# The second feed-forward chunk's first half moved ahead of the first chunk's second half, with both chunks dequantised in the last attention pair

**Profile.** One profiled execution on the slowest core, in us unless ns is written; L12 is line 12 of the kernel. 1 busy time (PEld: TensorE's weight loads), 2 busy tenths in 40 slices (PEclk: granted clock), 3 DMA queues, 4 the chain that ended last, 5 costly groups with the idle time before them and its releaser, 6 DMA issues.

```text
span 1113.2 us, 18771 instructions
## 1 busy us (share of the span) xinstructions
PE 1093.4 (98%) x6268; PEld 949.7 (85%) x6268; DVE 733.3 (66%) x1693; ACT 430.6 (39%) x1030; POOL 458.8 (41%) x329
## 2 busy tenths in 40 slices
PE   9999999999999999999999999999999988999998
PEld 7788878777989989999999899898898876888886
DVE  5745778996565665665566566666656686677775
ACT  4462332233443443443443444444343353222221
POOL 4554447884533534434434443443443321122121
PEclk9999999999999999999999999999999998999999
DMA  8433034543321321230231221221221121312312
GB/s 294 161 114 95 1 116 158 161 147 119 91 58 52 89 74 35 89 88 26 84 89 39 74 85 52 66 89 43 66 89 42 57 86 57 113 59 111 113 57 75
DMA packets 39242, 97.83 MB, mean 88 GB/s; under 512 B 5280, under 2 KB 7328, under 8 KB 39088
## 3 DMA queue, kind: packets, MB, share of 16 engines
q1 hardware_dynamic: 39008, 97.46, 27.2%
q10 hardware_dynamic: 208, 0.04, 0.0%
HBM read 78.61 MB, written 18.87 MB: 88 GB/s over the span
## 4 chain that ended last, share of the span: by engine, by line
PE 91%; DVE 5%; issue 2%; ACT 1%; POOL 0%; DMA 0%; DVEq 0%; POOLq 0%; ACTq 0%
PE psum L1442 25%; PE psum L1444 25%; PE psum L1443 25%; PE psum L1738 5%; PE psum L1670 5%; PE psum L1636 2%; DVE F L1242 2%; PE psum L1459 1%; PE psum L1466 1%; PE psum L1563 1%; DVE X L1146 1%; DVE X L1430 0%; DMA keys<-F 0%; PE psum L1515 0%; PE psum L1516 0%
## 5 line engine op out<-in xcount | busy, mean ns | idle before, releaser
L570 POOL TENSOR_TENSOR R<-RAW,R 128x1024 fp32r<-128x1024 f32 x48 | 115.0, 2410 | 185.6 <-ACT R L699 185.6
L1442 PE MATMUL psum<-R 128*128 128x512 f32 x464 | 187.8, 405 | 2.9 <-DVE X L1216 1.5
L1444 PE MATMUL psum<-R 128*128 128x512 f32 x464 | 181.5, 391 | 0.0
L1443 PE MATMUL psum<-R 128*128 128x512 f32 x464 | 181.3, 391 | 0.0
L699 ACT ACTIVATE R<-RAW 128x1024 fp32r<-128x1024 f32 (+3 forms) x123 | 100.5, 848 | 134.0 <-DVE RAW L1410 66.7
L1442 PE MATMUL psum<-R,cT 128*128 128x256 f32 x512 | 149.8, 293 | 0.0
L1444 PE MATMUL psum<-R,cT 128*128 128x256 f32 x512 | 144.6, 282 | 0.0
L1443 PE MATMUL psum<-R,cT 128*128 128x256 f32 x512 | 144.6, 282 | 0.0
L1315 DVE CUSTOM_DVE_ANT_0 RAW<-psum,RAW 128x128 f32<-128x128 f32 x256 | 59.2, 287 | 126.8 <-PE psum L1738 126.8
L664 POOL TENSOR_TENSOR RAW<-RAW 128x512 f32<-128x512 f32 x64 | 82.7, 1293 | 118.3 <-DVEq L1320 118.3
L915 ACT ACTIVATE RAW<-RAW,u_nmx 128x128 f32<-128x128 f32 x256 | 99.6, 392 | 26.9 <-DVE u_nmx L1319 26.9
(11 more groups left out here) (193 smaller groups left out, 2308.9 us busy)
## 6 DMA issues: line engine op xcount, KB each, us to landing
RAW<-in_weights SPq DMA_DIRECT2D x54, 512.0 KB, 4.3
kst<-keys SPq DMA_DIRECT2D x64, 256.0 KB, 2.7
keys<-F SPq DMA_DIRECT2D x44, 256.0 KB, 2.0
RAW<-in_words SPq DMA_DIRECT2D x11, 773.0 KB, 4.4
RAW<-in_scales SPq DMA_DIRECT2D x11, 768.0 KB, 5.7
keys<-kst SPq DMA_DIRECT2D x20, 256.0 KB, 2.2
kraw<-in_weights SPq DMA_DIRECT2D x10, 256.0 KB, 3.9
kraw<-in_weights SPq DMA_DIRECT2D x5, 512.0 KB, 4.8
```

What stands on the lines that cost most here:

```text
L570: pool.tensor_tensor(lo, raw, hi.bitcast(F32), ALU.subtract).then_inc(w_ready[part], 1)
L1442: pe.matmul(o, wh, mh, start=first, stop=False)
L1443: pe.matmul(o, wh, ml, start=False, stop=False)
L1444: return pe.matmul(o, wl, mh, start=False, stop=last)
```

**Starting point.**

| | before |
|---|---|
| median of three runs | 1115.11 us |
| profiled execution | 1115.47 us, span 1113.2 us |
| busy share of the span | TensorE 98%, VectorE 66%, GpSimd 41%, ScalarE 39% |
| end of the last pair and hand-over, 905 to 935 us | TensorE busy 23.3 of 30 us |
| granted TensorE clock | 1.00 for 855 to 912 us, 0.90 for 912 to 935 us, 0.94 for 935 to 955 us, 1.00 for 955 to 1100 us |
| chain that ended last | TensorE 91%, VectorE 5%, issue 2% |

**Task.**

```python
x = x + tanh(g_xattn[0]) * cross_attention(ctx, layernorm(x))
x = x + tanh(g_ffn[0]) * routed_low_rank_experts(layernorm(x))

# third block: 32 heads of 128, position bias, mask, output projection
y = rmsnorm(layernorm(x), ln_weight)
q, k, v = y @ w_q.T, ctx @ w_k.T, ctx @ w_v.T
attn = softmax(q @ k.T + position_bias, masked) @ v
x = x + tanh(g_xattn[1]) * (layernorm(x) + attn @ w_out.T)

# fourth block: 4-bit weights with one scale per 64, hidden width 1376
n = layernorm(x)
W1, W3, W2 = dequant(w1, s1), dequant(w3, s3), dequant(w2, s2)
x = x + tanh(g_ffn[1]) * ((silu(n @ W1.T) * (n @ W3.T)) @ W2.T)
```

**Change tried.**

- Chunk 0 gets weight buffers of its own (`f0_hi`, `f0_lo`, `fd0`, scales in `fs0`) in space that is free in the last pair, and chunk 1 takes the regular ones. Words and scales of both are loaded earlier. VectorE does the shift work (`nibbles`) of chunk 0 and chunk 1 in units 0 and 1 of the last pair, `scaled_0` in unit 0, and both parts of chunk 1's scaling in unit 3.
- TensorE's order after the last pair: all four second-head output tiles before the transposes of the first half of x (before, two of them stood behind); then both matrices of chunk 0 on the first half of x, W1 of chunk 1 on that half, the transposes of the second half of x, W3 of chunk 1, and then chunk 0's second half, chunk 0's output, chunk 1's second half and output. Chunks 2 to 10 loop as before.
- The output tiles of the drain use banks 1, 0, 7, 5 in place of 7, 5, 6, 0, so the first two wait for no bank.
- Statistics of x tiles 0 and 1 (`added_stats(8)`, `(9)`) are taken in unit 3 of the last pair and not after it.
- GpSimd does chunk 1's low parts between the two roots of the norm; ScalarE normalises the second half after those are done, and then does the first SiLU.
- Four input transposes early in the third block (tiles 4 to 7) are moved from within key pair 1 to its end and to key pair 2.

```diff
@@ -205,7 +205,7 @@
-            return 0 if i is PAIRS and k == 5 else 5 + place(i, k, first) % 3
+            return {2: 1, 3: 0, 4: 7, 5: 5}[k] if i is PAIRS else 5 + place(i, k, first) % 3
@@ -234,7 +234,8 @@
         f_hi, f_lo = R[:, 12288:12288 + CHUNK], R[:, 12288 + CHUNK:12288 + 2 * CHUNK]
-        h_hi, h_lo = R[:, 0:1024], R[:, 1024:2048]
+        f0_hi, f0_lo = R[:, 0:CHUNK], R[:, 2048:2048 + CHUNK]
+        h_hi, h_lo = R[:, 8192:9216], R[:, 9216:10240]
@@ -253,7 +254,9 @@
         fd = RAW2[:, 1024:1024 + CHUNK]
-        fd0 = XN[:, 4:7, :].rearrange("p b d -> p (b d)")
+        fd0 = R_F[:, 2048:2048 + CHUNK]
+        fd1 = XN[:, 4:7, :].rearrange("p b d -> p (b d)")
+        fs0 = RAW1[:, 2048:2048 + 2 * DC * P], F[:, 2048:2560]
         nw = RAW2[:, 3584:4096]
...
@@ -310,13 +313,15 @@
+        LN4 = LAST0 + 1
...
                 return (7, 2, 3, 4, 5, 6)[g % 6]
-            return (6, 7, 5, 4, 6, 7, 6, 7)[g - grp(LN3_T, 0)] if g <= LAST0 else (g + 4) % 8
+            return (6, 7, 5, 4, 6, 7, 6, 7)[g - grp(LN3_T, 0)] if g <= LAST0 else (2, 3, 6, 4, 5, 7, 6, 4)[g - LN4]
...
@@ -472,17 +475,21 @@
+            sp.wait_ge(w_ready[Q_MAIN], PAIRS)
+            sp.dma_start(fw, words[0]).then_inc(ld_words, 16)
+            sp.wait_ge(w_ready[V_ALL], PAIRS)
+            sp.dma_start(fs0[0], scales[0, :, 0:2 * DC * P]).then_inc(ld_scales_0, 16)
+            sp.dma_start(fs0[1], scales[0, :, 2 * DC * P:CHUNK]).then_inc(ld_scales_0, 16)
             sp.wait_ge(sc_done, PAIRS * 4 - 3)
...
-            sp.wait_ge(w_ready[Q_MAIN], PAIRS)
-            sp.dma_start(fw, words[0]).then_inc(ld_words, 16)
-            for k in (V_ALL, O_ALL):
-                sp.wait_ge(w_ready[k], PAIRS)
-            sp.dma_start(fs, scales[0]).then_inc(ld_scales, 16)
-            with sp.Fori(1, HC) as j:
+            sp.wait_ge(deq_s, 7)
+            sp.dma_start(fw, words[1]).then_inc(ld_words, 16)
+            sp.wait_ge(w_ready[O_ALL], PAIRS)
+            sp.dma_start(fs, scales[1]).then_inc(ld_scales, 16)
+            with sp.Fori(2, HC) as j:
                 sp.wait_ge(w_ready[O_ALL], PAIRS)
...
@@ -687,9 +694,11 @@
-            lows(0, fd0)
-            inverse_root(4)
-            with pool.Fori(1, HC) as j:
+            lows(0, fd0, f0_hi, f0_lo)
+            half_root(4, 0)
+            lows(1, fd1)
+            half_root(4, 1)
+            with pool.Fori(2, HC) as j:
                 lows(j)
...
@@ -902,10 +911,14 @@
                             q_main_high(i + 1)
+                        else:
+                            split_13(0, fd0, f0_hi)
+                            split_2(0, fd0, f0_hi)
                     if u in V_FILLS:
...
                     if u == 3 and last:
-                        split_13(0, fd0)
+                        split_13(1, fd1)
+                        split_2(1, fd1)
                     elif u == 3:
@@ -915,8 +928,6 @@
                     exped.then_inc(exp_s, 1)
-                    if u == 3 and last:
-                        split_2(0, fd0)
                     if u in V_FILLS and not (first and u == 0):
@@ -933,26 +944,37 @@
                 hi_T(LN4 + b, b, xT_hi)
-            act.wait_ge(f2_ready, 1)
+            act.preload_act_table(ACT.Silu)
+            def activated(j, t, done):
+                act.wait_ge(ab_done, done)
+                act.activation(hbuf[t], PS[hid_bank(t, 0)], ACT.Silu).then_inc(silu_s, 1)
+            def hidden_high(j, t):
+                for q in H_PARTS[t]:
+                    act.wait_ge(h_s, j * 3 + (q + 1))
+                    copy(h_hi[:, h_cols(q)], h_part(q)).then_inc(h_hi_s, 1)
+            act.wait_ge(f2_ready, 2)
             normalise(4, 1)
+            activated(0, 0, 1)
+            hidden_high(0, 0)
             for b in half(1):
                 hi_T(LN4 + b, b, xT_hi)
-            act.preload_act_table(ACT.Silu)
+            activated(0, 1, 5)
+            hidden_high(0, 1)
...
                 for t in range(2):
-                    act.wait_ge(ab_done, j * 4 + (2 * t + 1))
-                    act.activation(hbuf[t], PS[hid_bank(t, 0)], ACT.Silu).then_inc(silu_s, 1)
-                    for q in H_PARTS[t]:
-                        act.wait_ge(h_s, j * 3 + (q + 1))
-                        copy(h_hi[:, h_cols(q)], h_part(q)).then_inc(h_hi_s, 1)
+                    activated(j, t, j * 4 + (2 * t + 1))
+                    hidden_high(j, t)
                 if more:
...
-            with act.Fori(0, HC - 1) as j:
+            with act.Fori(1, HC - 1) as j:
                 chunk(j, True)
@@ -1193,9 +1215,15 @@
             def scaled(n, part, fd=fd):
-                dve.wait_ge(ld_scales, n * 16 + 16)
+                dve.wait_ge(ld_scales, n * 16)
                 dve.wait_ge(deq_s, n * 7 + 5)
...
+            def scaled_0():
+                dve.wait_ge(ld_scales_0, 32)
+                dve.wait_ge(deq_s, 5)
+                for part, scale in zip(W_PARTS, fs0):
+                    dve.tensor_tensor(fd0[:, part], fw[:, part], scale, ALU.mult).then_inc(deq_s, 1)
@@ -1253,12 +1281,12 @@
                 later_add(j, 1, out_free(0), kp_ps(j, KP_22), kp_u, 0)
+                if j == 2:
+                    for b in (6, 7):
+                        lo_T(grp(LN3_T, b), b, xT_hi, xT_lo)
                 later_add(j, 2, kp_u, kp_ps(j, KP_6), kp_u, 1)
...
                 later_add(j, 4, kp_out[1], kp_ps(j, KP_3), kp_out[1], 3)
-                if j == 1:
-                    for b in (4, 5):
-                        lo_T(grp(LN3_T, b), b, xT_hi, xT_lo)
                 later_add(j, 5, kp_u, kp_ps(j, KP_7), kp_u, 4)
@@ -1276,7 +1304,7 @@
                 if j == 1:
-                    for b in (6, 7):
+                    for b in (4, 5):
                         lo_T(grp(LN3_T, b), b, xT_hi, xT_lo)
@@ -1359,21 +1387,26 @@
                         query_sums(u)
-                    if u == 2 and last:
-                        nibbles(0)
                     if u == 3 and last:
-                        scaled(0, W_PARTS[0], fd0)
+                        for part in W_PARTS:
+                            scaled(1, part, fd1)
                     outs = [] if first and u == 1 else list(O_FILLS.get(u, []))
...
                         add_out(i, k, first)
+                    if u == 3 and last:
+                        added_stats(8)
                     maxima(u)
...
                         add_out(i, k, first)
+                    if u < 2 and last:
+                        nibbles(u)
+                    normed(u)
+                    if u == 0 and last:
+                        scaled_0()
                     if u == 3 and last:
-                        scaled(0, W_PARTS[1], fd0)
-                    normed(u)
+                        added_stats(9)
                     for k in outs[2:4]:
@@ -1381,8 +1414,6 @@
             pair(PAIRS - 1, last=True)
-            added_stats(8)
-            added_stats(9)
             added_stats(10)
@@ -1398,14 +1429,9 @@
-            half_stats(1)
-            norm_shift(4, 1)
-            for b in half(1):
-                lo_T(LN4 + b, b, xT_hi, xT_lo)
-            def hidden(j, t):
+            def hidden(j, t, done):
                 dve.wait_ge(silu_s, j * 2 + (t + 1))
-                dve.wait_ge(ab_done, j * 4 + (2 * t + 2))
+                dve.wait_ge(ab_done, done)
                 for q in H_PARTS[t]:
@@ -1415,22 +1441,35 @@
-            def chunk(j, more):
-                if more:
-                    dve.wait_ge(f13_ready, j + 1)
-                    dve.wait_ge(f2_ready, j + 1)
-                    dequantise(j + 1)
-                hidden(j, 0)
-                hidden_lo(j, 0)
-                hidden(j, 1)
-                hidden_lo(j, 1)
+            half_stats(1)
+            norm_shift(4, 1)
+            hidden(0, 0, 2)
+            hidden_lo(0, 0)
+            for b in half(1):
+                lo_T(LN4 + b, b, xT_hi, xT_lo)
+            def added_up(j):
                 for n in range(B):
...
-            with dve.Fori(0, HC - 1) as j:
+            hidden(0, 1, 6)
+            hidden_lo(0, 1)
+            added_up(0)
+            def chunk(j, more):
+                if more:
+                    dve.wait_ge(f13_ready, j + 1)
+                    dve.wait_ge(f2_ready, j + 1)
+                    dequantise(j + 1)
+                for t in range(2):
+                    hidden(j, t, j * 4 + (2 * t + 2))
+                    hidden_lo(j, t)
+                added_up(j)
+            with dve.Fori(1, HC - 1) as j:
                 chunk(j, True)
...
@@ -1610,20 +1647,24 @@
                     pe.wait_ge(kst_ready, EARLY_TILES)
+                if j == 2:
+                    input_tile(6)
                 term(bank_of(KP_22, 6), main(1), cT_hi[:, 2:4, 0:HALF], cT_lo[:, 2:4, 0:HALF], kp_done)
+                if j == 2:
+                    input_tile(7)
                 if j == 0:
...
                 term(bank_of(KP_6, 4), t(1), cs_hi[1], cs_lo[1], kp_done)
```

(87 more changed lines are left out.)

**Outcome.** The edit hardly moved the run time (+0.36%).

The changed kernel takes 1118.55 us (median of seven runs, 1117.15 to 1120.74); the kernel before takes 1114.87 us beside it (seven runs, 1113.62 to 1116.47). The ratio is 1.0036, 95% interval 1.0024 to 1.0048: slower by about 4 us. The forecast was 1111.7 us and faster.

What follows compares the result with a forecast made beforehand. TensorE, 98% busy, was taken to bound the kernel: 6 us gained at the hand-over, about 2 us given back, leaving 4 us, or about 1 us if the clock falls. Forecast 1111.7 us, range 1109.6 to 1115.0.

Steps and rivals of the forecast that it cites:

- About 8 us of waits and 2.8 us of slow clock at the hand-over before: Kernel before, attention to feed-forward, 906 to 931 us: TensorE loses about 8 us issue time, slow matmuls some 2.8 us more.
- The new banks remove the bank waits: Hand-over from attention to feed-forward: TensorE's standstill for a bank, 1.25 us before, goes.
- The norm of both halves starts some 2 us sooner, because GpSimd's low parts move elsewhere: Before chunk 0: earlier statistics and row maximum at 0.17 not 1.29 us start the norm 2 us sooner; chunk 0 near 918.
- The doubled weight work in the last pair as a risk of 2 to 3 us: Last pair: doubled shift and scaling delays softmax and TensorE 2 to 3 us; about 1117 us with clock down; slower, chance 0.07.
- Chunk 1's gap costs about 2 us: Between chunk 0's and chunk 1's output: only 5.4 us while VectorE dequantises chunk 2, 3.9 us; about 2 us new waiting.
- A wait of about 2.7 us for the SiLU: Chunk 0, near 924 us: TensorE waits about 2.7 us, as ScalarE's second normalisation, 2.93 us, precedes the SiLU freeing a bank.
- Six microseconds gained by about 933 us: After chunk 1's W1, transposes and W3 hide the second half's drain: about 933.5 us against 939.5 before, 6 us gained.
- The clock as a coin toss between 4 us and 1 us of gain: Whole kernel: 4 us gained if the clock stays up, about 1 us if it falls; about equally likely, first slightly ahead.

**Why the prediction was wrong.**

**The main cause.** The changed kernel is slower because chunk 1's output has to wait for VectorE. Chunk 1's first half is computed ahead of time, so only its second half, 24 matmuls or 5.4 us, lies between chunk 0's output and chunk 1's, where a normal chunk has 48. In that gap VectorE first dequantises chunk 2 (3.85 us), then makes chunk 1's hidden product and low part. TensorE stands still for 2.05 us and then runs eight matmuls at the lower clock, 1.6 us more. With only the dequantisation moved 14 us earlier, into a time when VectorE was idle, the wait and the slow matmuls are gone from the trace, and the kernel took 1112.96 us, 0.9989 of the kernel before; as changed it is 1.0036.

**The second cause.** GpSimd makes chunk 1's low parts between the two roots of the norm. Its 2.40 us subtraction starts 0.06 us before VectorE's shift of the norm, four values wide, and holds it for 2.36 us; normalisation, transposes and the start of chunk 0 come 2.2 us later. With GpSimd waiting for the shift, the shift lasts 0.16 us and the ratio falls to 1.0011. With both repairs the kernel took 1111.05 us, ratio 0.9964, close to the forecast of 1111.7 us but not by its sum, which had 2 us of waiting at chunk 1's output that this run does not have. The Trainium skill, page "SBUF — State Buffer", section "SBUF: two separate sides", says that the port pair shared by VectorE and GpSimd is an exclusive lock held for the whole instruction, also against a VectorE operation with two SBUF inputs if the GpSimd operation reads SBUF. The trace agrees: both operations have two SBUF inputs, GpSimd's starts first, and they end within 0.03 us of each other.

The forecast's sum was 6 us gained by the time that TensorE has done 48 matmuls of the feed-forward and all transposes, then 2 us given back at chunk 1's output. Measured were 1.9 us gained (937.67 against 939.59 us) and 3.8 us given back. The first term missed because chunk 0 started at 922.12 us and not near 918: about 2.2 us of that is the held shift, and most of the rest is the 1.3 us that TensorE lost in the last pair because chunk 1's weights came late, which the sum had left out. From chunk 0's start on, up to that point, the forecast held: 15.55 us measured, 15.5 forecast (918 to 933.5 us).

The steps of the prediction in turn:

- *About 8 us of waits and 2.8 us of slow clock at the hand-over before.* Right: 11.1 us in all.
- *The new banks remove the bank waits.* Right: both are gone.
- *The norm of both halves starts some 2 us sooner, because GpSimd's low parts move elsewhere.* Wrong, and this is the step that failed most plainly. The prediction had read that the row maximum lasted 1.29 us and not 0.17 us because GpSimd was at work (its subtraction then ran from 903.06 to 905.45 us, the row maximum to 905.48 us), but did not ask what stood beside the subtraction in its new place. It was the norm's shift, on the same chain: 1.29 us became 0.17 us at 905.9 us, and 0.15 us became 2.36 us at 913.7 us. The row maximum one unit earlier, 0.17 us before, took 1.73 us at 897.34 us, now that GpSimd made chunk 0's low parts from 896.65 us on; the trace shows no TensorE wait behind that one. ScalarE's first normalisation began at 916.13 us, against 914.19 us before.
- *The doubled weight work in the last pair as a risk of 2 to 3 us.* Right in kind and smaller, but left out of the sum: the words of chunk 1 could only be loaded after chunk 0 was scaled, VectorE waited 1.97 us for them, and TensorE lost 1.07 us, and 0.24 us more before its next scores. Moving VectorE's shift work for chunk 1 back to unit 2 did not help, 1.0038: there it stands beside GpSimd's subtractions and took 7.18 us in place of 2.03.
- *Chunk 1's gap costs about 2 us.* The wait was sized right (2.05 us), but the 1.6 us of slow matmuls behind it were not in the sum. Together they used up more than the 1.9 us gained before.
- *A wait of about 2.7 us for the SiLU.* In the changed kernel it was 0.92 us, because eight matmuls ahead of it were slow; with the input transposes of the third block put back the clock stayed up there and the wait was 2.51 us. The time from chunk 0's start to the end of the wait was 8.26 us in both, 8.1 by the forecast.
- *Six microseconds gained by about 933 us.* Wrong, 1.9 us, for the late start of chunk 0. The new order does hide the second half's copies: 3.2 us of lost issue became 1.07 us. But undoing the interleaving alone gave 1113.49 us, ratio 0.9997, so as built it cost more than it hid. With both causes repaired it gives 1111.05 us, 0.9964. Whether the old order with only the shift repaired would do as well was not run.
- *The clock as a coin toss between 4 us and 1 us of gain.* Wrong: it was counted once, at the old place. The traced execution of the kernel before, 1115.47 us at a mean granted clock of 0.996, was not its usual one: of 31 runs 22 had 0.998, with a median of 1113.80 us. The changed kernel had 0.994 to 0.996 in all seven. In its trace slow matmuls follow two waits, those that end at 922.12 and 956.22 us, and only the second group costs time, as the SiLU's wait covers the first. With chunk 2 dequantised earlier the mean was 0.9974, with both repairs 0.9979. A lower clock in more of the runs is most likely why the medians differ by 3.7 us where the two traces show 1.8 us; that link is read from the clocks and was not isolated.

What stays open is whether the moved input transposes of the third block cost something: with them put back the ratio was 1.0026 (1.0012 to 1.0039), too wide to tell from 1.0036.

**What to carry to other kernels.**

When work of the next stage is pulled ahead, look at where it was taken from: the shorter stretch left behind must still cover what the other engines do in it, and their order may have to be moved along. A wide GpSimd operation should not start just ahead of a small VectorE operation that a chain hangs on; one wait that puts it behind cost nothing here. The clock after each new stall belongs in the sum, unless a later wait for another engine covers it, and the clocks of the timed runs show whether the profiled execution is a typical one.

**What was not expected of the hardware.**

The granted clock fell after single short stalls, though not after each of them. After 2.05 us of standing still at 954 us, behind 24 us of matmuls without a wait, eight matmuls ran 0.43 us apart in place of 0.227 us; the stretch from 955 to 965 us, in which this lies, has a granted clock of 0.83:

```profile
955.00:965.00 10.00, 8.78 (x32) 7.10 (x33) 7.75 (x13) 3.21 (x6) 3.02 (x2) 0.83 0.45 158
```

The columns are the stretch, its length, busy time and count of TensorE, its weight loads, VectorE, ScalarE and GpSimd, the granted clock, and the share and GB/s of DMA. In the run with both repairs the wait of 2.52 us for the SiLU, too, was followed by six slow matmuls (1.2 us lost); there was no second wait, and the granted clock is 1.00 from 940 to 968 us. But in the changed kernel a wait of 2.59 us that ends at 166.95 us has no slow matmul behind it. And the same wait of 2.34 us before chunk 0 was followed by slow matmuls in the changed kernel and by none when the input transposes were put back.
